# Who adds up the rows of x: accumulating transfers asked for by GpSimd, in place of VectorE's additions

### Which function is being tuned?

```python
Wh = h @ W
e = leaky_relu((Wh @ a2)[:, None] + (Wh @ a1)[None, :], 0.2)
attention = softmax(where(adj > 0, e, -1e9), axis=1)
x = layernorm(x + elu(attention @ Wh))
```

### Which lines change?

x_sum and VectorE's seven additions and its fold go. GpSimd, which had nothing to do until the end, waits for the two pieces of each eighth of x and asks for a transfer from x_all to x_acc, 128 partitions of 4 KB: the first one a copy, the seven others accumulating, each after the one before has landed. Three accumulating transfers within x_acc (256, 128 and 64 KB) then fold it, and TensorE reads the first 128 columns.

```diff
--- before.py
+++ after.py
@@ -49,8 +49,6 @@
 SCORE_AFTER = {2: [2], 4: [3], 8: [4], 10: [5], 11: [6], 16: [7], 18: [8], 20: [9], 22: [10],
                32: [11], 34: [12], 36: [13], 38: [14], 39: [15]}
 ARGS_AFTER = {6: 1, 14: 2, 25: 3, 42: 4}
-SUM_AFTER = {12: 1, 24: 2, 27: 3, 29: 4, 40: 5, 43: 6, 45: 7}
-X_FOLD_AFTER = 47
 X_MEAN_AFTER = 49
 BASE_AFTER = 52
 MERGE_AFTER = {END[c] + MERGE_LAG - 1: c for c in range(1, NC - 1)}
@@ -122,7 +120,6 @@
         wts = sb("wts", [P, W_SLOTS, NQ])
 
         x_acc = sb("x_acc", [P, T, D])
-        x_sum = sb("x_sum", [P, D])
         x_mean = sb("x_mean", [P, E])
 
 
@@ -280,6 +277,22 @@
             nc.gpsimd.memset(x_mean[:, D:E], TINY)
             nc.gpsimd.memset(minus_half[:, :], -0.5).then_inc(s_const, 1)
             pool.wait_ge(s_const, 2)
+
+
+            for k in range(NB // T):
+                for piece in (2 * k, 2 * k + 1):
+                    pool.wait_ge(s_x[piece], 16)
+                part = x_all[:, k * T:k * T + T, :]
+                if k == 0:
+                    nc.gpsimd.dma_start(x_acc[:, :, :], part).then_inc(s_xa, 16)
+                else:
+                    pool.wait_ge(s_xa, 16 * k)
+                    nc.gpsimd.dma_start(x_acc[:, :, :], part, accum_op=ALU.add).then_inc(s_xa, 16)
+            for k, width in enumerate((T // 2, T // 4, T // 8)):
+                pool.wait_ge(s_xa, 16 * (NB // T + k))
+                nc.gpsimd.dma_start(x_acc[:, 0:width, :], x_acc[:, width:2 * width, :], accum_op=ALU.add)\
+                    .then_inc(s_xs if width == 1 else s_xa, 16)
+
             for n, (lo, hi) in enumerate(UNITS):
                 pool.wait_ge(s_var, n + 1)
                 nc.gpsimd.tensor_tensor(rstd[:, lo:hi], var_eps[:, lo:hi], minus_half[:, 0:hi - lo], ALU.pow)\
@@ -351,7 +364,7 @@
                     last.then_inc(s_merge, 1)
                 if i == X_LESS1_AFTER:
 
-                    act.wait_ge(s_xa, 1)
+                    act.wait_ge(s_xa, 16)
                     act.wait_ge(s_z, T)
                     nc.scalar.activation(x_less1, x_less1, ACT.Copy, bias=-1.0).then_inc(s_xl, 1)
 
@@ -461,12 +474,6 @@
                     last = nc.vector.scalar_tensor_tensor(out=m, in0=m, scalar=f[:, c:c + 1], in1=sums,
                                                           op0=ALU.mult, op1=ALU.add)
                 last.then_inc(s_merge, 1)
-
-            def sum_x(k):
-                if k >= 2:
-                    dve.wait_ge(s_xa, k - 1)
-                nc.vector.tensor_tensor(x_acc[:, :, :], x_all[:, 0:T, :] if k == 1 else x_acc[:, :, :],
-                                        x_all[:, k * T:k * T + T, :], ALU.add).then_inc(s_xa, 1)
 
             score(0)
             score(1)
@@ -500,14 +507,6 @@
                     exponents(ARGS_AFTER[i])
                 if i in MERGE_AFTER:
                     merge(MERGE_AFTER[i])
-                if i in SUM_AFTER:
-                    sum_x(SUM_AFTER[i])
-                if i == X_FOLD_AFTER:
-                    dve.wait_ge(s_xa, NB // T - 1)
-                    after(nc.vector.tensor_tensor(x_acc[:, 0:4, :], x_acc[:, 0:4, :], x_acc[:, 4:8, :], ALU.add))
-                    after(nc.vector.tensor_tensor(x_acc[:, 0:2, :], x_acc[:, 0:2, :], x_acc[:, 2:4, :], ALU.add))
-                    nc.vector.tensor_tensor(x_sum[:, :], x_acc[:, 0, :], x_acc[:, 1, :], ALU.add).then_inc(s_xs, 1)
-
                 if i == BASE_AFTER:
                     dve.wait_ge(s_xm, 1)
                     dve.wait_ge(s_const, 2)
@@ -734,9 +733,9 @@
                 if i + W_SLOTS < NB:
                     last.then_inc(s_used, 1)
                 if i == X_MEAN_AFTER:
-                    pe.wait_ge(s_xs, 1)
+                    pe.wait_ge(s_xs, 16)
                     pe.wait_ge(s_const, 2)
-                    nc.tensor.matmul(x_mean_ps, over_n[:, :], x_sum[:, :], start=True, stop=True).then_inc(s_xm, 1)
+                    nc.tensor.matmul(x_mean_ps, over_n[:, :], x_acc[:, 0, :], start=True, stop=True).then_inc(s_xm, 1)
                 if i == NB - 6:
                     transposes(0)
                     transposes(1)
```

### Where does the old version spend its time?

The page is one execution under the profiler, slowest core; times in us unless marked ns, Lnnn a source line. Parts: engine busy times, 40 slices in busy tenths (PEclk is TensorE's granted clock), DMA queues, the critical chain, the costliest instruction groups (busy, mean ns, idle before and its releaser), DMA issues.

```text
span 147.6 us, 3040 instructions; the slowest of 8 cores (146.5 to 147.6 us)
## 1 busy us (share of the span) xinstructions
PE 132.2 (90%) x1102; PEld 127.3 (86%) x1102; DVE 124.4 (84%) x303; ACT 97.1 (66%) x169; POOL 3.7 (2%) x13
## 2 busy tenths in 40 slices
PE   7979599999999998999999999999999999988500
PEld 7848599999899988999999998999999999988300
DVE  0566798699989799999999799999999996596570
ACT  4265965888777777876665769699999710920541
POOL 2000000000000000000000000000000000003030
PEclk9999999999999999999999999999999999999975
DMA  6799999999999999999999999999999930000112
GB/s 95 195 318 315 345 328 313 364 331 323 343 321 305 302 320 359 344 303 325 329 362 331 300 310 345 305 356 347 323 334 336 355 135 0 0 0 4 36 36 71
DMA packets 12399, 38.61 MB, mean 262 GB/s; under 512 B 1376, under 2 KB 2144, under 8 KB 12384
## 3 DMA queue, kind: packets, MB, share of 16 engines
q1 hardware_dynamic: 12384, 38.41, 80.0%
HBM read 37.88 MB, written 0.52 MB: 260 GB/s over the span
## 4 chain that ended last, share of the span: by engine, by line
PE 46%; DMA 23%; DVE 10%; SPq 7%; issue 5%; ACT 4%; POOL 2%; ACTq 0%; DVEq 0%; POOLq 0%
PE acc_a L647 26%; DMA adj<-adjT 23%; PE acc_b L647 19%; SPq L258 4%; SPq L244 3%; DVE wts L436 2%; ACT mask L305 2%; DVE wts L444 2%; POOL rstd L285 2%; DVE stats L568 1%; DVE x_all L544 1%; DVE x_all L561 1%; DVE x_acc L468 1%; PE acc_b L720 1%; ACT x_all L373 1%
## 5 line engine op out<-in xcount | busy, mean ns | idle before, releaser
L305 ACT ACTIVATE mask<-adj 128x1024 bf16<-128x1024 int32 (+1 forms) x65 | 66.6, 1033 | 21.5 <-DMA adj<-adjT 20.7
L647 PE MATMUL acc_a<-z_all,wts 128*128 128x129 f32 x640 | 75.3, 276 | 3.9 <-DVE wts L436 3.0
L647 PEld LDWEIGHTS acc_a<-z_all,wts 128*128 128x128 f32 x640 | 72.8, 192 | 5.8 <-issue 3.6
L436 DVE SCALAR_TENSOR_TENSOR wts<-r,u,mask 128x1024 f32<-128x1024 f32 (+1 forms) x50 | 60.7, 1238 | 6.2 <-ACT mask L305 5.5
L647 PE MATMUL acc_b<-z_all,wts 128*128 128x129 f32 x384 | 44.8, 276 | 0.6 <-DVE wts L436 0.5
L647 PEld LDWEIGHTS acc_b<-z_all,wts 128*128 128x128 f32 x384 | 43.6, 192 | 1.6 <-issue 0.8
L322 ACT ACTIVATE z_all<-x_all,z_all 128x128 f32<-128x128 f32 x64 | 24.0, 387 | 0.0
L444 DVE SCALAR_TENSOR_TENSOR wts<-r,u,mask 128x512 f32<-128x512 f32 x32 | 21.7, 746 | 2.7 <-ACT mask L305 2.7
L414 DVE SCALAR_TENSOR_TENSOR dot<-x_all,k_key 128x128 f32<-128x128 f32 x64 | 14.8, 288 | 1.4 <-DMA x_all<-x 1.3
L361 ACT ACTIVATE s_t<-acc_b 128x256 f32<-128x256 f32 (+2 forms) x4 | 1.3, 381 | 12.8 <-PE acc_b L710 12.8
L468 DVE TENSOR_TENSOR x_acc<-x_acc,x_all 128x1024 f32<-128x1024 f32 x6 | 7.3, 1220 | 0.0
(11 more groups left out here) (62 smaller groups left out, 50.0 us busy)
## 6 DMA issues: line engine op xcount, KB each, us to landing
adj<-adjT SPq DMA_DIRECT2D x64, 512.0 KB, 17.4
x_all<-x SPq DMA_DIRECT2D x16, 256.0 KB, 15.8
out<-x_all SPq DMA_DIRECT2D x2, 128.0 KB, 1.8
out<-x_all SPq DMA_DIRECT2D x1, 192.0 KB, 2.4
wa_t<-WTa SPq DMA_DIRECT2D x1, 65.0 KB, 1.8
w_in<-W SPq DMA_DIRECT2D x1, 64.0 KB, 16.5
out<-x_all SPq DMA_DIRECT2D x1, 64.0 KB, 2.3
```

The source lines that it names most:

```text
L305: return nc.scalar.activation(mask[:, i % MASK_SLOTS, lo:hi], adj[:, i % ADJ_SLOTS, lo:hi], ACT.Relu, scale=OPEN)
L436: return nc.vector.scalar_tensor_tensor(out=wts[:, i % W_SLOTS, lo:hi], in0=r[:, lo:hi], scalar=u[:, i:i + 1], in1=mask[:, i % MASK_SLOTS, ...
L647: return nc.tensor.matmul(acc(c, t), lhs, z_all[:, j, :], start=j == START[c] and place(c, t)[1] == 0, stop=j == END[c] - 1, skip_group_ch ...
```

### How fast was the old version?

| | us |
|---|---|
| median of 3 runs (149.31 to 149.96) | 149.72 |
| the profiled execution | 149.38 |
| its span, slowest core (all cores 146.5 to 147.6) | 147.6 |
| TensorE matmuls busy | 132.2 (90%) |
| VectorE busy | 124.4 (84%) |
| ScalarE busy | 97.1 (66%) |
| GpSimd busy | 3.7 (2%) |
| the hardware DMA queue, 38.41 MB, share of 16 engines' span | 80.0% |

### Faster or slower?

New time over old: 1.1639, so slower.

The changed kernel takes 174.37 us (173.62 to 174.64), against 149.52 us of the kernel before on the same chip: a ratio of 1.1639, 95% interval 1.1598 to 1.1681. It is 24.9 us slower. The span of the profiled execution went from 147.6 to 171.8 us.

A forecast was written before the change was run, and what follows sets the result against it. DMA engines and TensorE were taken to be full at once. Of 14 us of added DMA time 9 us reach the end, less 1 us that VectorE gives back: 158 us, between 150 and 170; slower at 0.76.

The forecast's parts named there:

- What bounds the kernel: From 20 to 120 us the 16 DMA engines (share 0.96 to 1.01) and TensorE (19.75 to 20.00 of 20 us) are full.
- VectorE's freed 10 us: Seven sums of about 1.22 us and the short fold leave VectorE, near 10 us; 1 us of it shortens the kernel.
- The other side: If 332 GB/s limits main memory only, transfers inside the chip run beside adj for nothing; the kernel ends at 148.5 us.
- The price of a byte: 4.65 MB written at 332 GB/s, priced like adj: 14 us of DMA time on full engines.
- the upper bound: An accumulating transfer also reads its destination, so the added DMA time may be up to twice as much, 26 us.
- The fraction that reaches the end: About two thirds of the 14 us of added DMA time lengthen the kernel: 9 us.
- the long chain of eight dependent transfers and three folds: GpSimd's sum of x should end before TensorE wants the mean near 108 us.

### Why was the prediction wrong in size and right in direction?

The main cause of the 24.9 us: the sums moved from VectorE, where they held next to nothing up (TensorE was busy 98.61 of the 100 us from 20 to 120 us), to DMA engines that were already full, and did so as a chain of dependent transfers that TensorE has to wait for. Two parts, each shown alone, add up. With all transfers kept but the mean taken from another block, so that nothing waits for them, the kernel is 9.1% slower than before (13.7 us of 151.46): that is the bytes. With each transfer cut to 64 KB and the wait kept, it is 6.8% slower (10.3 us): that is the wait, with the lower clock behind it. With both taken away it is at 0.9999 of the time before. 9.1% + 6.8% = 15.9%, and the whole change measured 16.4% (16.0 to 16.8).

- **What bounds the kernel: right.** I said that DMA engines and TensorE are full at once and that DMA has no slack while x is loaded. After the change TensorE was busy 68.4 us of the stretch from 20 to 100 us, against 78.7, at a DMA share of 1.01 to 1.03 throughout.
- **VectorE's freed 10 us give back 1 us: not contradicted, but not shown alone.** With the transfers small and unwaited for, the time is the same within 0.3%; what is left of the transfers there may have cost what VectorE gave back. TensorE had been idle for only 1.4 of the 100 us from 20 to 120 us with the sums in place, so there was little to win.
- **The other side, that transfers within the chip run beside adj for nothing: wrong for these transfers.** The total stayed at 322 GB/s from 20 to 120 us, against 327 before, although 4.65 MB of the changed kernel's traffic never touches main memory. Plain copies of the same size did raise it, to 349 GB/s, and displaced only about half of their bytes of loads, so that rival was partly right for copies. The Trainium skill, page "DMA: Bandwidth & Descriptors", section "Issuing engines are not separate DMA queues", says that transfers of every issuing engine run on the same 16 DMA engines and interleave. By that rule the displaced adj is what one should see, and the trace agrees: ScalarE's wait for adj went from 20.7 to 38.5 us.
- **The price of a byte, mis-sized.** I wrote 14 us of DMA time "if a byte within the chip memory costs what a byte of adj costs", saw that an accumulating transfer might cost up to twice that, and then went on with the 14 alone: 9 us at the end, less 1. With plain copies in place of accumulation the kernel lost 6.4 us of 151.46, near that 8; accumulating, it lost 13.7. The engine time per MB was 4.9 us against 2.5. The 4.72 MB took 23.0 us of the 16 engines, near the 26 that I had named as the upper bound. The fraction that reaches the end, two thirds, was a guess without a working, and it came out near: 13.7 of 23.0 us accumulating, 6.4 of 11.9 as copies, with VectorE's relief in both.
- **The step that failed: "the long chain of eight dependent transfers and three folds should still end before TensorE wants the mean near 108 us".** The time of this chain was not worked out, and the wait for it was put at nothing; the transfers had a price by bytes only. Each landed 8 to 11 us after it was asked for, 512 KB in 9.9 us and 64 KB in 8.1. Five of them stand behind the last piece of x: it landed at 83.7 us, and the chain ended 47.2 us later, at 130.9. TensorE, itself late, was ready for the mean at 120.3 us and waited 10.6 us. With the bytes alone the kernel would take 163 us; this term, 10 to 11 of the 24.9 us, carries it to 174.

Why 8 us? Not the size: the three folds, of 256, 128 and 64 KB, took 8.34, 8.37 and 8.06 us. The accumulation is a part of it, and not the larger one: as plain copies beside adj, 512 KB landed in 8.7 us, 256 KB in 7.4 and 128 KB in 6.4, against 10.0, 9.2 and 10.0 accumulating (with nothing waiting for them in either kernel). What counts most is the load on the engines: the same accumulating transfer of 64 KB landed in 2.3 us when adj was through, against 8.0 beside it. As an estimate, five transfers at 2.3 us would have ended near 97 us, by 83.7 + 5 x 2.3 + 1.8 us of issue, before TensorE wants the mean; two of the five have 512 KB, for which no run shows a quiet time.

The Trainium skill, page "DMA: Bandwidth & Descriptors", section "Anatomy of one DMA — SWDGE (gpsimd) path", gives about 2.0 us and the bytes over 436 GB/s for one transfer that GpSimd asks for, which makes an estimate of 2.2 us for 64 KB. The quiet transfer of this case agrees with that (2.3 us); the loaded ones (8 us) do not, and here the loaded ones decide.

There is a rival for the 8 us. The Trainium skill, page "SBUF — State Buffer", section "SBUF: two separate sides", warns that some VectorE operations lock GpSimd out, so that its requests starve. In the changed kernel the last fold was in flight from 122.84 to 130.90 us while VectorE, itself waiting for the mean, was busy for 0.56 us, and it took 8.06 us; the fold before it took 8.37 us with VectorE busy for 7.70 of 8.8 us. So VectorE's work made no difference to these two. Where inside the DMA engines the small transfer stands and waits was not tried.

### What carries over to other kernels?

Before work is handed to "idle" DMA, look at the DMA share of the stretch in which it would run: at 1.00 the transfers take their time from the loads. Here each MB that was copied displaced about 0.5 MB of them, and each MB that was accumulated 1.3 MB; an accumulating byte cost the engines 1.9 times a copied one. Cost a chain of dependent transfers by the landing time that small transfers have under that load, counted from when its last input lands, and not by bytes: it was 8 us or more a link here, and five links of it were longer than the slack. VectorE's sums were cheap to keep: 1.2 us each, with TensorE busy 98.61 of 100 us beside them.

### What did the runs show of the hardware?

- Accumulating transfers that GpSimd asked for landed 8 to 11 us after the request beside a DMA share of 1.0, nearly whatever their size (medians 8.1 us for 64 KB, 9.9 us for 512 KB), and in 2.3 to 2.4 us (64 KB) once the loads were through. Plain copies beside the loads landed in 8.7 us (512 KB) and 6.4 us (128 KB).
- An accumulating transfer within the chip memory took 4.9 us of the 16 engines per MB, a plain copy 2.5, a load from main memory 3.0. Cut into transfers of 64 KB, accumulating took 7.6 us per MB (6.0 us for 0.79 MB).
- The wait on TensorE cost more than its own length. The changed kernel by stretches around it, with the columns as above:

```profile
122.80:131.00 8.20, 0.06 (x1) 0.06 (x1) 0.56 (x1) 7.33 (x12) 0.87 (x1) 0.67 1.03 338
131.00:134.00 3.00, 3.00 (x14) 3.00 (x15) 2.16 (x3) 2.13 (x3) 0.00 (x0) 0.50 0.90 322
134.00:137.00 3.00, 3.00 (x21) 3.00 (x21) 3.00 (x6) 0.00 (x0) 0.00 (x0) 0.71 0.32 126
```

TensorE had been idle for 10.6 us when its work came back; the granted clock then was 0.50, which is 1.2 GHz of 2.4. It rose within the next stretch and was 1.00 again from 136 us on. The 40 matmuls from 131.53 us took 6.67 us, against 40 x 0.115 = 4.6 us at the full clock (80 took 9.21 us before the change): some 2 us more.
